# Attention scores computed a second time, keys on partitions, in place of transposed exponentials; whole-row low weights; loops written out

### Which function is being tuned?

```python
# block 0: 14 x 14 windows, relative position terms
attn = einsum('bqc,bkc->bqk', q * scale, k)
attn = attn.reshape(-1, 14, 14, 14, 14) + rel_h[..., None] + rel_w[..., None, :]
out = softmax(attn.reshape(-1, N, N)) @ v; out = out @ proj_w + proj_b
...
# block 2: causal attention in blocks of 64 tokens; block 3: attention over 256 tokens
s = (q * scale) @ k.T            # block 2: plus a mask
out = softmax(s) @ v @ w_proj
...
# mixture of experts, 8 experts, 2 per token
h = silu(x @ gate_bank[e]) * (x @ up_bank[e])
y += gate[:, e] * (h @ down_bank[e])
```

### What does the change do?

- Attention: the exponentials are no longer transposed. The scores of a unit are computed a second time with keys on partitions, and matmuls of the minima (as weights, broadcast over columns) with a negated identity add them to it in PSUM. One activation per unit writes exp straight in the form that the value product reads, into a ring of 6 buffers; the transposes, VectorE's copies and the split activations are gone. Block 2 adds its mask a second time, turned.
- Values: the products of two heads are issued together, alternating between two column groups, with all queries of a unit in one matmul; a group of four heads shares a bank as before.
- The second low matmul of the experts has 128 rows, the lower 64 of its weights set to zero once by GpSimd.
- Block 0's remaining tokens are laid out with 64 columns per image in place of 60.
- Constants of the second pass are loaded and prepared once; all loops are written out, so that waits have constant values.

```diff
...
-PADS = WIN * WIN
-RKEYS = PADS + 2 * REST
+PADS = WIN * WIN - 4
+RKEYS = PADS + 2 * 64
...
-        P = place("work", 0, [128, 3, 512])
-        PT = place("work", 3 * 512, [128, 2, 512])
-        neg_max = sb("neg_max", [128, 36, 4])
-        rden = sb("rden", [128, 2, GROUP, 4])
+        PT = place("work", 0, [128, RING, 512])
+        neg_max = sb("neg_max", [128, 36, 4], F32R)
+        rden = sb("rden", [128, 2, 4, GROUP])
...
-            with pool.Fori(0, PAIRS) as it:
+            for it in range(PAIRS):
...
+            nc.gpsimd.memset(w_low[64:128, :, 1].bitcast(F32), 0.0).then_inc(w_pad, 1)
+            pool.wait_ge(w_pad, 1)
...
-            def attention(it, A, groups, scores, ptrans, pvs, heads_in=None):
+            def attention(it, A, groups, scores, turned_scores, values, heads_in=None):
                 units = GROUP * len(groups)
-                for i in range(units + 5):
+                def outputs(g, half):
+                    pe.wait_ge(*A["ex"].at(it, GROUP * g + 2 * half + 2))
+                    if g >= 2 and half == 0:
+                        pe.wait_ge(*A["at"].at(it, g - 1))
+                    last = values(g, range(2 * half, 2 * half + 2), ps[:, O_BANKS[g % 2]])
+                    if half:
+                        last.then_inc(A["pv"].sem, 1)
+                def turn_back(g):
+                    w, tiles, _ = groups[g]
+                    pe.wait_ge(*A["oe"].at(it, g + 1))
+                    for i in range(tiles):
+                        last = tp(ps[0:w, O_BANKS[g % 2], 128 * i:128 * i + 128], OT[:, g % 2, w * i:w * i + w], ident[:])
+                    last.then_inc(A["bk"].sem, 1)
+                for i in range(units + 6):
                     if i < units:
-                        if i >= 3:
-                            pe.wait_ge(*A["ex"].at(it, i - 2))
-                        scores(i, ps[:, i % 3]).then_inc(A["s"].sem, 1)
+                        if i >= 2:
+                            pe.wait_ge(*A["mx"].at(it, i - 1))
+                        scores(i, ps[:, S_BANKS[i % 2]]).then_inc(A["s"].sem, 1)
+                    if 2 <= i < units + 2:
+                        u = i - 2
+                        pe.wait_ge(*A["mx"].at(it, u + 1))
+                        if u >= 2:
+                            pe.wait_ge(*A["ex"].at(it, u - 1))
+                        turned_scores(u, ps[:, T_BANKS[u % 2]]).then_inc(A["st"].sem, 1)
                     if heads_in and i < HP - 2:
                         heads_in(i + 2)
-                    if 2 <= i < units + 2:
-                        u = i - 2
-                        pe.wait_ge(*A["ex"].at(it, u + 1))
-                        if u >= 2:
-                            pe.wait_ge(*A["pt"].at(it, u - 1))
-                        ptrans(u, P[:, u % 3], ps[:, 3 + u % 2]).then_inc(A["tr"].sem, 1)
-                    if 3 <= i < units + 3:
-                        u = i - 3
-                        g, j = divmod(u, GROUP)
-                        if j == 0 and g >= 3:
-                            pe.wait_ge(*A["at"].at(it, g - 2))
-                        pe.wait_ge(*A["pt"].at(it, u + 1))
-                        w = groups[g][1]
-                        pvs(u, PT[:, u % 2], ps[:, 5 + g % 3, w * j:w * j + w]).then_inc(A["pv"].sem, 1)
-                    if i >= 8 and i % GROUP == 0:
-                        g = i // GROUP - 2
-                        rows, w, _, _ = groups[g]
-                        wait_apart(pe, A["oe"].at(it, g + 1))
-                        for j in range(GROUP):
-                            last = tp(ps[0:w, 5 + g % 3, rows * j:rows * j + rows], OT[0:rows, g % 2, w * j:w * j + w],
-                                      ident[0:rows, 0:rows])
-                        last.then_inc(A["bk"].sem, 1)
+                    if i >= 5 and i % 2 and i < units + 5:
+                        outputs(*divmod(i // 2 - 2, 2))
+                    if i >= 9 and i % GROUP == 1:
+                        turn_back(i // GROUP - 2)
+                assert (units + 5) % GROUP == 1
...
+                def plus_max(u, o, rows, tiles, n):
+                    for i in range(tiles):
+                        lhsT = neg_max[0:rows, u, i:i + 1].to_broadcast([rows, n])
+                        last = mm(o(i), lhsT, minus_r[0:rows, 0:rows].unsqueeze(1).to_broadcast([rows, 2, rows]),
+                                  start=False, stop=i == tiles - 1, skip_group_check=True)
+                    return last
+                def turned0(u, bank):
+                    kind, h = divmod(u, HEADS)
+                    hp = h // 2
+                    q, k, kr = ((qE, kE, kRE), (qO, kO, kRO))[h % 2]
+                    if kind == 2:
+                        for g in range(2):
                             for kt in range(2):
-                                last = tp(bank[0:WROWS, WROWS * (2 * kt + i):WROWS * (2 * kt + i) + WROWS],
-                                          p[0:WROWS, 196 * i + WROWS * kt:196 * i + WROWS * kt + WROWS],
-                                          ident[0:WROWS, 0:WROWS])
-                    else:
-                        for kt in range(2):
-                            last = tp(bank[:, 128 * kt:128 * kt + 128], p[:, 128 * kt:128 * kt + 128], ident[:])
+                                mm(bank[:, 128 * kt + 64 * g:128 * kt + 64 * g + 64],
+                                   kr[:, hp, 64 * g + 128 * kt:64 * g + 128 * kt + 128],
+                                   q[:, hp, WCOLS + 64 * g:WCOLS + 64 * g + 64], start=g + kt == 0, stop=False,
+                                   skip_group_check=True)
+                        return plus_max(u, lambda i: bank[:, 0:256].rearrange("p (k c) -> p k c", k=2), 128, 1, 128)
+                    for kt in range(2):
+                        mm(bank[0:WROWS, 196 * kt:196 * kt + 196],
+                           k[:, hp, 196 * kind + WROWS * kt:196 * kind + WROWS * kt + WROWS],
+                           q[:, hp, 196 * kind:196 * kind + 196], start=kt == 0, stop=False, skip_group_check=True)
+                    return plus_max(u, lambda i: bank[0:WROWS, 0:392].rearrange("p (k c) -> p k c", k=2)[
+                        :, :, WROWS * i:WROWS * i + WROWS], WROWS, 2, WROWS)
+                def values0(g, heads, bank):
+                    kind = g // 3
+                    for kt in range(2):
+                        for j in heads:
+                            u = GROUP * g + j
+                            h, pt = u % HEADS, PT[:, u % RING]
+                            o = bank[VW * j:VW * j + VW]
+                            if kind < 2:
+                                last = mm(o[:, 0:196], vW[0:WROWS, 2 * kind + kt, h, :],
+                                          pt[0:WROWS, 196 * kt:196 * kt + 196], start=kt == 0, stop=kt == 1,
+                                          skip_group_check=True)
+                            else:
+                                for i in range(2):
+                                    last = mm(o[:, 64 * i:64 * i + 64], vR[:, i, kt, h, :],
+                                              pt[:, 128 * kt + 64 * i:128 * kt + 64 * i + 64],
+                                              start=kt + i == 0, stop=kt == 1 and i == 1, skip_group_check=True)
                     return last
-                def pvs0(u, pt, o):
-                    kind, h = divmod(u, HEADS)
-                    for kt in range(2):
-                        for i in range(2):
-                            if kind < 2:
-                                last = mm(o[VW * i:VW * i + VW, :], vW[0:WROWS, 2 * kind + kt, h, :],
-                                          pt[0:WROWS, WROWS * (2 * kt + i):WROWS * (2 * kt + i) + WROWS],
-                                          start=kt == 0, stop=kt == 1)
-                            else:
-                                last = mm(o[0:VW, 64 * kt:64 * kt + 64], vR[:, kt, i, h, :],
-                                          pt[:, 128 * i + 64 * kt:128 * i + 64 * kt + 64], start=i == 0, stop=i == 1)
-                    return last
...
+                def masks(turned):
+                    return l2_mask[:, turned].unsqueeze(1).to_broadcast([128, NAT, 128])
                 def scores2(u, bank):
                     heads_ready(u, qa2, ka2)
-                    mm(bank, identb[:], l2_mask[:], start=True, stop=False, skip_group_check=True)
+                    mm(bank, identb[:], masks(0), start=True, stop=False, skip_group_check=True)
                     r = slice(SLOT * (u % 2), SLOT * (u % 2) + SLOT)
                     for t in range(NAT):
                         last = mm(bank[:, 128 * t:128 * t + 128], qA[r, u // 2, 128 * t:128 * t + 128],
                                   kA[r, u // 2, 128 * t:128 * t + 128], start=False, stop=t == 3, skip_group_check=True)
                     return last
-                def pvs2(u, pt, o):
+                def turned2(u, bank):
```

(157 more changed lines are left out.)

77 lines of the change are left out of this document (32 added, 45 removed).

### What does the profiler show before the change?

How to read it: one execution, slowest core, us unless ns; L and a number is a source line. 1 busy time by engine, 2 the same in 40 slices (tenths; PEclk the granted TensorE clock), 3 DMA queues, 4 the chain that set the end, 5 groups by cost and what they waited for, 6 DMA issues and landing times.

```text
span 907.5 us, 14324 instructions
## 1 busy us (share of the span) xinstructions
PE 775.8 (85%) x4512; PEld 548.4 (60%) x4520; DVE 558.3 (62%) x1362; ACT 368.5 (41%) x859; POOL 187.1 (21%) x211
## 2 busy tenths in 40 slices
PE   2989979897858987979879869669975999999997
PEld 0667656565625665677657646437664676666665
DVE  3477959447575863668867467667845454455444
ACT  4666732126434533766712146236523222131320
POOL 6100020131021000100020140110004546263551
PEclk9979968969877995969969979769976999999999
DMA  9511010100000010320010030000001103011001
GB/s 227 152 52 38 1 57 1 36 0 1 1 1 1 1 54 3 91 84 2 1 56 15 21 130 2 0 1 1 2 1 66 65 1 123 7 65 65 0 0 35
DMA packets 16772, 33.13 MB, mean 37 GB/s; under 512 B 2816, under 2 KB 10945, under 8 KB 15680
## 3 DMA queue, kind: packets, MB, share of 16 engines
q1 hardware_dynamic: 16704, 32.30, 11.6%
HBM read 28.02 MB, written 4.27 MB: 36 GB/s over the span
## 4 chain that ended last, share of the span: by engine, by line
issue 54%; PE 31%; POOL 6%; DVE 5%; DMA 2%; SPq 1%; ACT 1%; POOLq 0%; DVEq 0%; ACTq 0%
PE ps L696 24%; PE ps L1117 4%; POOL rstd L554 3%; PE ps L1120 2%; DMA rel_scratch<-shared_rows 1%; SPq L460 1%; PE ps L690 1%; DVE shared_work L1447 1%; POOL a_tok L577 1%; POOL x_mid L609 0%; DVE yn L1465 0%; POOL x_mid L613 0%; SPq L431 0%; DMA w_l_qrel<-in_l_qrel 0%; POOL shared_work L603 0%
## 5 line engine op out<-in xcount | busy, mean ns | idle before, releaser
L1180 ACT ACTIVATE shared_work<-ps,neg_max 98x196 f32<-98x196 f32 (+3 forms) x360 | 128.6, 414 | 70.4 <-DVE neg_max L1531 68.5
L554 POOL TENSOR_TENSOR rstd<-veps,half_neg 128x1 f32<-128x1 f32 x57 | 30.9, 550 | 472.7 <-DVE veps L1470 472.7
L1531 DVE TENSOR_REDUCE neg_max<-ps 98x2 f32<-98x392 f32 (+3 forms) x168 | 96.3, 575 | 39.6 <-PE ps L830 13.8
L696 PE MATMUL ps<-yP,w_high 128*128 128x512 f32 x288 | 93.3, 433 | 5.8 <-DVE yP L1760 5.8
L1785 DVE TENSOR_TENSOR he<-ps,silu 128x512 f32<-128x512 f32 x48 | 33.2, 691 | 97.0 <-ACT silu L1385 95.7
L1385 ACT ACTIVATE silu<-ps 128x512 f32<-128x512 f32 x48 | 28.7, 599 | 157.5 <-PE ps L696 157.5
L1543 DVE COPY shared_work<-ps 128x512 f32<-128x512 f32 (+2 forms) x144 | 86.0, 597 | 9.9 <-PE ps L987 5.5
L648 POOL TENSOR_TENSOR h_low<-he,h_high 128x512 fp32r<-128x512 f32 x48 | 61.4, 1283 | 106.3 <-DVE h_high L1789 91.0
L696 PE MATMUL ps<-yP,w_low 128*128 128x512 f32 x192 | 80.0, 451 | 0.0
L696 PEld LDWEIGHTS ps<-yP,w_high 128*128 128x128 f32 x288 | 47.6, 192 | 31.9 <-issue 27.7
L696 PEld LDWEIGHTS ps<-yP,w_low 128*128 128x128 f32 x192 | 36.2, 188 | 39.5 <-issue 35.3
(11 more groups left out here) (242 smaller groups left out, 1528.7 us busy)
## 6 DMA issues: line engine op xcount, KB each, us to landing
e_raw<-in_e_gu SPq DMA_DIRECT2D x8, 1152.0 KB, 5.1
shared_k_tok<-in_f_w SPq DMA_DIRECT2D x4, 576.0 KB, 5.1
e_down<-in_e_down SPq DMA_DIRECT2D x8, 288.0 KB, 5.3
rel_scratch<-shared_rows SPq DMA_DIRECT2D x8, 248.1 KB
x_in<-in_x SPq DMA_DIRECT2D x3, 480.0 KB, 3.2
shared_work<-in_l_wk SPq DMA_DIRECT2D x2, 576.0 KB
shared_work<-in_l_wq SPq DMA_DIRECT2D x2, 576.0 KB
w_l_w<-in_l_w SPq DMA_DIRECT2D x2, 576.0 KB, 9.1
```

The source lines that it names most:

```text
L554: nc.gpsimd.tensor_tensor(rstd[:, t:t + 1], veps[:, t:t + 1], half_neg[:, t:t + 1], ALU.pow).then_inc(L["rstd"].sem, 1)
L696: last = mm(o, lhsT, rhs, start=i == 0, stop=i == len(pairs) - 1)
L1180: last = nc.scalar.activation(P[r, u % 3, c0:c1], ps[r, u % 3, s0:s0 + c1 - c0], ACT.Exp, bias=neg_max[r, u, n:n + 1], scale=-1.0)
L1531: last = v.tensor_reduce(neg_max[r, i, 0:n], ps[r, i % 3, c0:c0 + n * w].rearrange("p (n w) -> p n w", w=w), AX.X, ALU.min)
```

### What were the times without the change?

| what | value |
|---|---|
| busy in the span | PE 775.8 us (85%), DVE 558.3 (62%), ACT 368.5 (41%), POOL 187.1 (21%) |
| block 0 attention, 80 to 100 us | PE 19.94 of 20 us, DVE 17.57, ACT 12.55, granted clock 1.00 |
| block 2 attention, 220 to 240 us | PE 19.25, DVE 14.42, ACT 12.60, granted clock 1.00 |
| block 3 attention, 300 to 320 us | PE 20.00, DVE 17.23, ACT 12.28, granted clock 1.00 |
| experts, 860 to 880 us | PE 20.00, DVE 9.68, ACT 6.25, POOL 11.60, granted clock 1.00 |
| block 0: starts of the value matmuls of two neighbouring units | 87.00 and 88.25 us |
| block 2: starts of the minima of neighbouring units | 225.41, 227.27 and 229.12 us |
| block 2: starts of the score matmuls and of the transposes of a unit | 226.57 and 227.16 us |
| block 3: starts of the score matmuls of two neighbouring units | 306.70 and 308.27 us |
| issues that PEld idled on, all stages | 102.9 us, 283 times |

### Faster or slower?

Slower: a run takes 1.8% more time than it did.

The changed kernel took 931.74 us (median of 4, 923.27 to 938.56) against 911.99 before: 1.0184 times as long, 95% interval 1.0104 to 1.0263. The profiled execution has a span of 931.0 us, 23.5 more than the 907.5 before. The mean granted clock of TensorE fell from 0.885 to 0.835. By the page TensorE was busy 26.6 us longer in all, VectorE 102.5 us less.

What follows compares the result with a forecast made beforehand. TensorE was taken to bound every stage touched. Experts -21, block 3 -4, block 2 +12, longer attention ends +6 and constants -15 summed to -22 us, or 891 us; the forecast was 890 us, range 863 to 914.

Steps and rivals of the forecast that it cites:

- at the full granted clock: TensorE in the three attentions and the experts: claimed busy 19 to 20 of 20 us at full clock, bounding the kernel.
- the added work of block 2: Attention of block 2: second mask, four more scores and four minimum matmuls replace transposes; 0.5 us more per unit, +12 us.
- The experts: Products of five matmuls: whole-row low matmuls at the high ones' pace, 1.32 us instead of 1.54, 96 times, -21 us.
- Block 0: Attention of block 0: four transposes exchanged for four matmuls of 196 columns, about even over 72 units; longer ends separate.
- Block 3: Attention of block 3: two more score and two minimum matmuls replace transposes, 0.1 us less for 48 units, -3 to -5 us.
- The rest: Idle time before weight loads and second pass: constants prepared once and waits on constants save an estimated 15 us.
- The contrary case: Attentions: added matmuls run at present slow pace, blocks 0, 2, 3 grow 58 us, kernel about 930 us; chance of slower 0.14.

### Why was the prediction wrong?

**The main cause.** The prediction was 890 us, faster; the kernel took 931.7, slower. The attention of block 2 went from 29.6 us to 72.6 and 63.3 in the two passes, +76.6 us, since TensorE ran most of it at 1.2 GHz (granted clock 0.51 and 0.62) where it had 2.4 GHz before. With that attention alone put back, the kernel took 859.9 us, 52.7 less than the kernel before. With two more mask matmuls of 512 columns a unit in it, thus with more work, the changed kernel took 890.5 us in place of 931.7. Those 48 matmuls cost about 0.21 us each, 10 us, so the clock was worth about 41 + 10 = 51 us (an estimate from these times).

**The step that failed: "at the full granted clock".** The prediction read 1.00 in the windows of all three attentions before and carried it over to the new mixture of matmuls. It priced the added work of block 2, a second mask, four turned scores and four minimum matmuls in place of four transposes, at 0.5 us a unit, 12 us. At the full clock the unit is 2.88 us (6.60 for two with two extra masks a unit, less 0.42 for these) against 1.86 before and 5.10 at the half clock, so that term was 1.02 x 24 = 24 us and itself sized at half. Its own rows gave 0.32 us for the mask and 0.59 for four short matmuls; some 0.4 us of this was taken off as issue time, for which no row stood, and the values, taken as unchanged, went from 0.36 to 0.50 us a unit. The other 52 us of the 76.6 are the clock (and the somewhat longer ends of the stage). Being busy by the profile was no protection: PE was busy 70.7 of 72 us in the first pass, and in the second the clock fell from 1.00 to 0.50 within 576 to 584 us while PE worked 7.1 of 8 us. The Trainium skill, page "TensorE: Matmul & The Clock Gate", Part 1, says that TensorE is throttled by default and that activity releases it. The trace agrees that idle time costs the clock (after 5.6 us of idle time ahead of block 2 the transposes ran at 0.50), but not that a TensorE busy by the profile gets it back. Which matmuls were issued mattered here: without the four turned score matmuls on 64 rows the clock was 1.00 and block 2 took 33.3 us in both passes; without the four minimum matmuls on 128 rows, as many, it was 0.50 for the first 42 us of each pass, and block 2 took 53.6 and 58.2. These are single runs. Why those matmuls matter stays open: block 3 has such scores too, twice as wide, and held 1.00.

**The experts: right in kind, sized too small.** Expected were 1.32 us for a product of five matmuls in place of 1.54, -21 us. It fell to 1.14 us, 96 x 0.40 = 38 us; the stretch after the last attention lost 35.6. The kernel before with the whole-row low weights alone took 882.5 us against 912.6, and its product 1.13 us. The error was to take the spacing of the high matmuls, 0.263 us, as free of the switch: a burst of three already bore part of it (0.79 us before, 0.68 now), and all five now take 0.23 each. The Trainium skill, page "TensorEngine Tiling (Array Packing)", section Key Properties, says that a change of tiling mode drains TensorE; the times are in line with it, 0.4 us less once no matmul of 64 rows stood among the five.

**Block 0: expected even apart from 2 us for its longer ends, gained 18.4 us.** A unit fell from 1.25 us (87.00 to 88.25 before) to 1.03 (values at 86.48 and, two units on, at 88.54): matmuls of 196 columns stand in for the transposes, each value matmul takes all queries of the unit, and VectorE, which had been 17.6 us of 20 busy, no longer copies. Which of these gave it, no run separates.

**Block 3: expected -3 to -5 us, and 2 us for its longer ends; it was +6.0.** The steady unit hardly moved, 1.60 us (values at 345.89 and, two units on, at 349.08) against 1.57, so most of the 6 us lies in the ends of the stage. The pair of turned scores and the pair of minimum matmuls were guessed at 0.28 us each; they take 0.33 and 0.43, and the minimum matmuls are the ones on 128 rows between those on 64. The guess did not give its own saving either: 0.56 us in place of transposes of 0.59 is 0.03 us a unit, not 0.1.

**The rest: expected -15 us for constants prepared once and waits on constants.** All stretches outside the attentions and the experts moved by +1.8 - 2.7 - 5.0 + 0.7 = -5.2 us. The 102.9 us that the weight loads of one helper had idled on issue were no reserve beside the experts' term: 63.0 of them (27.7 + 35.3) stood before the high and low matmuls of the experts' products of five, and with whole-row low weights alone, loops still rolled, the 102.9 fell to 45.1 us (34.6 in the changed kernel). Most of that idle time belonged to the matmul on 64 rows and was counted there already.

**The contrary case named a time near the measured one, 930 us, for another reason.** It had the short matmuls at their present slow pace in all three blocks, 58 us more. Blocks 0 and 3 together gained 12.4, and block 2 at the full clock would have cost 24, so its nearness is luck. Its sum does not come out at 930 either: 913 + 58 - 21 is 950, or 935 with the 15 us for the rest.

### What carries over to other kernels?

A granted clock of 1.00 in a stage belongs to its present mixture of matmuls. Before short matmuls on part of the rows, one weight load each, replace others, price the stage at both clocks: here the half clock cost twice as much as the added work. If a stage is busy almost without gaps and still shows 0.5, test it by issuing a harmless wide matmul more (here masks of 512 columns written twice), or by taking a set of the short ones out; if the time falls by more than that work explains, the clock is the cause. And where matmuls on 64 and on 128 rows alternate in a gapless loop, padding with zero weights is a gain by itself (30 us of 912 here).

### What did the runs show of the hardware that was not expected?

- Work added made the kernel faster: 48 matmuls of 512 columns more, 931.7 to 890.5 us.
- The granted clock fell from 1.00 to 0.50 with PE busy for 7.1 of 8 us, and in the first pass averaged 0.51 over 72 us in which PE was busy for 70.7.
- Of two sets of four 128-column matmuls a unit, the kernel without the one on 64 rows had the full clock all through block 2 (862.5 us), the kernel without the one on 128 rows only near the end of it (912.8 us); one run each.
- Value products of four heads over four column groups took 1.87 us for four units at the half clock, two by two 1.86 us for two units.
- When the clock comes up in such a stage varies: with the attention of block 2 as before and all else changed, block 2 took 29.5 us in the first pass, and 34.7 in the second, where the clock was 0.50 from 525 to 535 us.
